# Attention and experts in one loop: gate banks, score banks, and the slots of the helpers moved

**Profiler page.** One profiled execution on the slowest core, in us unless ns is written; L12 is line 12 of the kernel. 1 busy time (PEld: TensorE's weight loads), 2 busy tenths in 40 slices (PEclk: granted clock), 3 DMA queues, 4 the chain that ended last, 5 costly groups with the idle time before them and its releaser, 6 DMA issues.

```text
span 1127.2 us, 17032 instructions
## 1 busy us (share of the span) xinstructions
PE 892.1 (79%) x5074; PEld 476.5 (42%) x5074; DVE 623.7 (55%) x1895; ACT 525.7 (47%) x1238; POOL 358.0 (32%) x460
## 2 busy tenths in 40 slices
PE   0778627787786888888888888888898888888875
PEld 0667501222222445445444545445455443334433
DVE  5666489666665555454544545545454556667312
ACT  1444400555554455444554445545454455556562
POOL 5344400644644122112222122211222213434454
PEclk9998955888988999899998999999999998889896
DMA  6677890568886412214122131322312226653442
GB/s 183 199 245 233 270 135 25 133 146 215 181 203 169 86 44 70 60 45 89 45 70 58 48 85 43 71 57 62 76 39 71 57 53 127 154 113 115 142 134 86
DMA packets 110949, 125.07 MB, mean 111 GB/s; under 512 B 30224, under 2 KB 87824, under 8 KB 110864
## 3 DMA queue, kind: packets, MB, share of 16 engines
q1 hardware_dynamic: 97680, 92.49, 34.5%
q0 software_dynamic: 8960, 27.34, 7.8%
q10 hardware_dynamic: 4224, 4.19, 1.2%
HBM read 71.35 MB, written 52.24 MB: 110 GB/s over the span
## 4 chain that ended last, share of the span: by engine, by line
PE 55%; DVE 9%; issue 7%; DMA 6%; ACT 4%; POOL 2%; SPq 1%; POOLq 0%; DVEq 0%; ACTq 0%
PE ps_gu L1082 12%; PE ps_o L1064 12%; PE ps_ring L1024 9%; PE ps_s L1050 9%; PE ps_x L1100 6%; DVE masked_out L917 3%; DMA slots_scratch<-rows,slot 3%; DVE neg_max L915 2%; PE ps_x L1094 2%; PE ps_x L1074 2%; DMA k_stack<-parts_scratch 2%; PE ps_gu L1130 1%; POOL slots_scratch L770 1%; DVE inner L979 1%; PE ps_ring L1034 1%
## 5 line engine op out<-in xcount | busy, mean ns | idle before, releaser
L896 ACT ACTIVATE prob<-ps_s 128x512 f32<-128x512 f32 (+3 forms) x768 | 359.6, 493 | 437.2 <-PE ps_s L1050 435.0
L917 DVE CUSTOM_DVE_ANT_0 masked_out<-ps_ring,mask_b 128x256 bf16<-128x256 f32 (+3 forms) x512 | 232.2, 488 | 178.9 <-PE ps_ring L1024 173.8
L1024 PE MATMUL ps_ring<-k_stack,q_stack 96*128 96x512 bf16 (+3 forms) x768 | 248.1, 358 | 59.6 <-DMA k_stack<-parts_scratch 30.4
L1050 PE MATMUL ps_s<-q_stack,k_stack 99*128 99x512 bf16 (+3 forms) x768 | 255.9, 348 | 1.4 <-ACT prob L896 0.8
L915 DVE TENSOR_REDUCE neg_max<-ps_ring 128x1 f32<-128x512 f32 x256 | 171.2, 689 | 149.7 <-PE ps_ring L1024 145.5
L1082 PE MATMUL ps_gu<-we,sx 128*128 x576 | 176.6, 402 | 44.7 <-DVE inner L979 37.8
L777 POOL DMA_INDIRECT y_scratch<-slot_out,slot_in x72 | 70.6, 980 | 332.1 <-ACT slot_out L859 312.6
L1064 PE MATMUL ps_o<-prob,v_ext 128*32 128x512 f32 (+3 forms) x1536 | 168.9, 514 | 3.0 <-ACT heads_out L837 1.6
L817 POOL TENSOR_SCALAR_AFFINE_SELECT prob<-prob 128x512 f32<-128x512 f32 x128 | 81.2, 639 | 222.3 <-ACT prob L896 221.4
L1024 PEld LDWEIGHTS ps_ring<-k_stack,q_stack 96*128 96x128 bf16 x768 | 72.8, 101 | 163.8 <-issue 48.6
L1082 PEld LDWEIGHTS ps_gu<-we,sx 128*128 128x128 f32 x576 | 100.4, 197 | 81.8 <-issue 65.5
(11 more groups left out here) (143 smaller groups left out, 1020.6 us busy)
## 6 DMA issues: line engine op xcount, KB each, us to landing
parts_scratch<-part SPq DMA_DIRECT2D x96, 128.0 KB, 2.9
q_stack<-parts_scratch SPq DMA_DIRECT2D x96, 128.0 KB, 3.5
k_stack<-parts_scratch SPq DMA_DIRECT2D x96, 128.0 KB, 3.8
slots_scratch<-we POOLq DMA_DIRECT2D x8, 1156.5 KB, 7.9
slot_in<-slots_scratch SPq DMA_DIRECT2D x72, 128.5 KB, 2.2
rows<-xn_scratch SPq DMA_DIRECT2D x32, 256.0 KB, 4.0
we<-y_scratch SPq DMA_DIRECT2D x32, 256.0 KB, 3.1
we<-in_x SPq DMA_DIRECT2D x8, 512.0 KB, 4.6
```

What stands on the lines that cost most here:

```text
L896: nc.scalar.activation(prob[:, s % P_SETS, h, :w], ps_s[:, U % S_BANKS, :w], ACT.Exp, scale=SCALE).then_inc(exp_done, 1)
L917: last = nc.vector.tensor_tensor_reduce(masked_out[:, slot, w * r:w * (r + 1)], src[:, r], m["mask_b"][:, SW - w:], -1.0, -MASKED, ALU.add ...
L1024: last = nc.tensor.matmul(ps_ring[:, slot, w * r:w * (r + 1)], q_stack[:PR, n % STACKS, h + r, P * j:P * (j + 1)], k_stack[:PR, n % STACKS ...
L1050: nc.tensor.matmul(ps_s[:, U % S_BANKS, :w], k_stack[:SR, n % STACKS, h, P * i:P * (i + 1)], q_stack[:SR, n % STACKS, h, first:first + w], ...
```

**Starting point.**

| | before |
|---|---|
| median of three runs | 1128.59 us |
| the profiled execution's own time | 1128.86 us |
| its span in the trace | 1127.2 us |
| TensorE busy | 892.1 us (79%) |
| VectorE busy | 623.7 us (55%) |
| ScalarE busy | 525.7 us (47%) |
| GpSimd busy | 358.0 us (32%) |
| mean granted clock of TensorE | 0.911 |

**Task.**

```python
x = L0_attn_idx                      # (4, 1024, 256) float32
xn = _layernorm(x)
# attention: 16 heads of 16, causal, over 1024 positions, 4 sequences
scores = jnp.einsum('bhqd,bhkd->bhqk', q, k) * scale
attn = jax.nn.softmax(jnp.where(causal, scores, -jnp.inf), axis=-1)
attn_out = merge_heads(jnp.einsum('bhqk,bhkd->bhqd', attn, v)) @ Wo + bo
# experts: 8 of 256 x 256 x 256, the two best of each token, weighted
for e in range(8):
    g = jnp.clip(silu(xn @ Wg[e]), -7.0, 7.0)
    ffn_out = ffn_out + ((g * (xn @ Wu[e])) @ Wd[e]) * w_e
out = x + attn_out + ffn_out
```

**Modification.**

`ps_gu` becomes two banks that the tiles use in turn, and the score banks go from three to two. The down product of a tile now writes its own gate bank (it was `ps_x`), so the turn of the next x waits for the copy of h and no more for the copy of y, and the up products wait for the copy of y of the tile two back and no more for the product of the tile before. The slots of a tile's actions are moved. The stacks of group n + 2 are all loaded at step 0 of group n for n below 12 (they were spread over steps 0 to 5); after that they are spread as before. In the output part the products, the sums and the stores come later behind their parts, and both output banks are gate banks.

```diff
-S_BANKS = 3
+S_BANKS = 2
+SPREAD_FROM = 12
-SLOT_LOAD, X_TURN, X_COPY = expert_slots(-1.6), expert_slots(0), expert_slots(0.06)
-UP = [expert_slots(v) for v in (0.25, 0.42, 0.59, 0.76)]
-GATE, SILU, INNER = expert_slots(0.82), expert_slots(0.92), expert_slots(1.05)
-H_TURN, H_COPY, DOWN = expert_slots(1.35), expert_slots(1.41), [expert_slots(v) for v in (1.66, 1.72)]
-Y_COPY, SEND = expert_slots(1.78), expert_slots(1.95)
+SLOT_LOAD, X_TURN, X_COPY = expert_slots(-1.3), expert_slots(0), expert_slots(0.05)
+UP = [expert_slots(v) for v in (0.3, 0.48, 0.66, 0.84)]
+GATE, SILU, INNER = expert_slots(0.88), expert_slots(1), expert_slots(1.12)
+H_TURN, H_COPY, DOWN = expert_slots(1.5), expert_slots(1.55), [expert_slots(v) for v in (1.8, 1.9)]
+Y_COPY, SEND = expert_slots(1.95), expert_slots(2.1)
 OUT_LOAD, OUT_FIRST, OUT_BIASED, OUT_PRE, OUT_TURN, OUT_HIGH = (out_slots(v) for v in (-9, -1, -1, 1, 0, 0.5))
-OUT_LOW, OUT_PROJECT, OUT_TWO, OUT_RESULT, OUT_STORE = (out_slots(v) for v in (1.5, 3, 4.5, 5, 6))
+OUT_LOW, OUT_PROJECT, OUT_TWO, OUT_RESULT, OUT_STORE = (out_slots(*v) for v in ((1.5, 1), (4.5, 1.7), (6, 2.7), (6.5, 3), (7.5, 4)))
# out_slots(after, last): `last` holds for the last eight tiles
-        ps_x, ps_gu = ps("ps_x", [P, SW]), ps("ps_gu", [P, SW])
-        ps_out = (ps_x, ps_gu)
+        ps_x, ps_gu = ps("ps_x", [P, SW]), ps("ps_gu", [P, 2, SW])
+        ps_out = (ps_gu[:, 0], ps_gu[:, 1])
# SyncE, the loop
-                    if s < len(Q_PARTS) and n < GROUPS - 2:
-                        wait(sp, scores_done, HG * (NS * n + s))
+                    if s == 0 and n < SPREAD_FROM:
+                        wait(sp, scores_done, HG * NS * n)
+                        for part in range(len(Q_PARTS)):
+                            load_stack(sp, m, parts_dram, n + 2, part)
+                    if s < len(Q_PARTS) and SPREAD_FROM <= n < GROUPS - 2:
+                        sp.wait_ge(scores_done, HG * (NS * n + s))
                         load_stack(sp, m, parts_dram, n + 2, s)
# ScalarE, VectorE: ps_gu -> ps_gu[:, k % 2] in gating, silus, products
-                nc.scalar.activation(y_out[:, k % MOE_RING], ps_x[:, :C], ACT.Copy, scale=0.5).then_inc(y_copied, 1)
+                nc.scalar.activation(y_out[:, k % MOE_RING], ps_gu[:, k % 2, :C], ACT.Copy, scale=0.5).then_inc(y_copied, 1)
# TensorE
             def turn_x(k):
-                wait(pe, y_copied, k - 1)
+                wait(pe, h_copied, k - 1)
             def up(k, i, e):
-                    wait(pe, inner_ready, k)
+                    wait(pe, y_copied, k - 1)
             def turn_h(k):
-                if k + 1 < MOE_TILES:
-                    pe.wait_ge(x_copied, k + 2)
-                else:
-                    pe.wait_ge(y_copied, k)
+                pe.wait_ge(x_copied, min(k + 2, MOE_TILES))
             def down(k, c, e):
-                last = nc.tensor.matmul(ps_x[:, :C], ...)
+                last = nc.tensor.matmul(ps_gu[:, k % 2, :C], ...)
-                        for j in [j for j in experts if j < k - 1]:
+                        for j in [j for j in experts if j < k - 2]:
```

More of the change, by code:

```diff
@@ L579, with out_slots @@
 OUT_GAP = (GROUP_COUNT * (GROUPS - 0.4) - FIRST_OUT) / (TILES - LAST_OUT)
[L582 to L586, removed]
-SLOT_LOAD, X_TURN, X_COPY = expert_slots(-1.6), expert_slots(0), expert_slots(0.06)
-UP = [expert_slots(v) for v in (0.25, 0.42, 0.59, 0.76)]
-GATE, SILU, INNER = expert_slots(0.82), expert_slots(0.92), expert_slots(1.05)
-H_TURN, H_COPY, DOWN = expert_slots(1.35), expert_slots(1.41), [expert_slots(v) for v in (1.66, 1.72)]
-Y_COPY, SEND = expert_slots(1.78), expert_slots(1.95)
+def out_slots(after, last=None):
+    last = after if last is None else last
+    return {**{slot_at(FIRST_OUT + OUT_GAP * t + 100 * after): t for t in range(TILES - LAST_OUT)},
+            **{slot_at(GROUP_COUNT * GROUPS - 120 * v + 100 * last): t
+               for t, v in enumerate((12, 9, 6, 3, 0, -2, -4, -6), TILES - LAST_OUT)}}
+SLOT_LOAD, X_TURN, X_COPY = expert_slots(-1.3), expert_slots(0), expert_slots(0.05)
[3 more added lines that the diff above has]
+Y_COPY, SEND = expert_slots(1.95), expert_slots(2.1)
 OUT_LOAD, OUT_FIRST, OUT_BIASED, OUT_PRE, OUT_TURN, OUT_HIGH = (out_slots(v) for v in (-9, -1, -1, 1, 0, 0.5))
-OUT_LOW, OUT_PROJECT, OUT_TWO, OUT_RESULT, OUT_STORE = (out_slots(v) for v in (1.5, 3, 4.5, 5, 6))
+OUT_LOW, OUT_PROJECT, OUT_TWO, OUT_RESULT, OUT_STORE = (out_slots(*v) for v in ((1.5, 1), (4.5, 1.7), (6, 2.7), (6.5, 3), (7.5, 4)))
 def core_phase(nc, m, a, parts_dram, xn_dram, slots_dram, attn_dram, y_dram, out):
@@ L847, in gating @@
                 wait(act, silu_ready, k)
-                nc.scalar.activation(gate[:], ps_gu[:, :I], ACT.Tanh, scale=0.5).then_inc(gate_ready, 1)
+                nc.scalar.activation(gate[:], ps_gu[:, k % 2, :I], ACT.Tanh, scale=0.5).then_inc(gate_ready, 1)
             def copy_h(k):
@@ L972, in silus @@
                 wait(dve, inner_ready, k)
-                nc.vector.scalar_tensor_tensor(out=silu[:], in0=gate[:], scalar=1.0, in1=ps_gu[:, :I],
+                nc.vector.scalar_tensor_tensor(out=silu[:], in0=gate[:], scalar=1.0, in1=ps_gu[:, k % 2, :I],
                                                op0=ALU.add, op1=ALU.mult).then_inc(silu_ready, 1)
@@ L978, in products @@
                 wait(dve, h_turned, k - 1)
-                nc.vector.scalar_tensor_tensor(out=inner[:, k % 2], in0=silu[:], scalar=2 * LIMIT, in1=ps_gu[:, I:],
+                nc.vector.scalar_tensor_tensor(out=inner[:, k % 2], in0=silu[:], scalar=2 * LIMIT, in1=ps_gu[:, k % 2, I:],
                                                op0=ALU.min, op1=ALU.mult).then_inc(inner_ready, 1)
@@ L1080, in up @@
                     pe.wait_ge(x_copied, k + 1)
-                    wait(pe, inner_ready, k)
-                last = nc.tensor.matmul(ps_gu[:, I * side:I * (side + 1)], xt[:, k % 2, c], w_moe[:, e, c, I * side:I * (side + 1)],
+                    wait(pe, y_copied, k - 1)
+                last = nc.tensor.matmul(ps_gu[:, k % 2, I * side:I * (side + 1)], xt[:, k % 2, c], w_moe[:, e, c, I * side:I * (side + 1)],
                                         start=c == 0, stop=c == KC - 1)
@@ L1099, in down @@
                     pe.wait_ge(h_copied, k + 1)
-                last = nc.tensor.matmul(ps_x[:, :C], ht[:, k % 2, c], w_moe[:, e, c, 2 * I:], start=c == 0, stop=c == KC - 1)
+                last = nc.tensor.matmul(ps_gu[:, k % 2, :C], ht[:, k % 2, c], w_moe[:, e, c, 2 * I:], start=c == 0, stop=c == KC - 1)
                 if c == KC - 1:
```

**Forecast.** The prediction took TensorE to bound the kernel while expert tiles pass. It summed 1128.6 - 73.7 (37.8 + 20.2 + 8.4 + 7.3) + 16 + 12 to about 1083 us, with a range of 1062 to 1112 us.

**Effect.** The edit saved 4.9% of the run time.

The changed kernel took 1070.6 us (median of four runs, 1070.34 to 1077.05), the kernel before 1127.28 us (median of four, 1122.26 to 1131.12): a ratio of 0.9513, 95% interval 0.946 to 0.9566. It is faster by 56.7 us, 4.9%. The profiled execution took 1070.41 us, its span is 1068.8 us, and the mean granted clock of TensorE rose from 0.911 to 0.931.

What follows compares the result with a forecast made beforehand.

Steps and rivals of the forecast that it cites:

- 7.7 of 60 us: While expert tiles pass: TensorE's idle time in a 60 us window, claimed to lie on the path.
- 37.8 us for the bank: Before the up products: waits for the previous tile's product still reading the one gate bank, 37.8 us, to be removed.
- 20.2 us for y: Before the turn of x: waits for the copy of y out of the shared bank, 20.2 us, to be removed.
- 12 us coming back as short latencies: Elsewhere in the kernel: some 12 us of the removed waits were to return as waits for short latencies.
- the loss of the third score bank costs some 16 us: At weight loads of scores: with two banks they wait for a later exponential, adding some 16 us.
- the ring of maxima: In the score steps: row maxima have only two banks, claimed to pace a slot nearly as tightly as the scores will.
- half of the 31.7 us: At weight loads of scores, which already wait 31.7 us for an exponential: half was taken as new waits, some 16 us.
- The rival: In each of 192 steps TensorE loses one 0.60 us exponential: 115 us, about 1170 us total; slower by over 1%: chance 0.07.
- the work itself stays the same: Whole kernel: the change was to remove waits and leave the work unchanged, so no term was put down for it.
- the one wait of 8.4 us: At the attention stack loads: loading early should end one wait of 8.4 us.
- most of 7.3 us: In the output part: later output products should end most of 7.3 us of waits; the sum counts 7.3 us.

**Why the prediction was right, and what it missed.**

The main cause is the second gate bank. With only the wait that a single gate bank makes put back into the changed kernel, the time rose from 1070.6 to 1105.4 us, and groups 4 to 11 (where the expert tiles pass) from 509.5 to 548.0 us. By the medians that is 35 of the 57 us, by the ratios to the kernel before (0.9768 against 0.9513) 29 of 55 us, in both over half. The second part is the later slots of the output products: with the old ones the kernel took 1086.8 us (ratio 0.9612), and groups 12 to 14, 130.4 us after the change, were as long as before, 144.2 us.

- **That TensorE bounds the stretch and its waits lie on the path: right.** The prediction took the idle time of TensorE while expert tiles pass, 7.7 of 60 us, as time that could be won, and put it down to one gate bank and to y in the x bank. Both waits are gone from the trace after.
- **That the removed waits add up, 37.8 us for the bank and 20.2 us for y, with 12 us coming back as short latencies: the terms were mis-sized, both ways.** In groups 4 to 11 the 58.0 us removed brought 30.2 us less idle time, so about 28 us came back in other waits of the chain: 22.0 us for `inner` before the turn of h (3.2 us before), 8.1 us for the copied x (6.9 us before), 4.0 us for a late slot load. The waits aren't independent either: with the gate wait alone back, the stretch was only 6.0 us shorter than in the kernel before, though the copy of y no longer held anything. Here TensorE, which runs its program in order, went from about half of the removed time straight into the next waits.
- **That the loss of the third score bank costs some 16 us: mis-sized, nothing of it can be measured.** Two score banks in the kernel before gave a ratio of 0.9997 (0.9952 to 1.0042), though TensorE's waits for exponentials rose from 0.8 to 8.3 us over the whole trace. The prediction had the argument (the ring of maxima has two banks already, and a maximum takes 0.69 us against 0.60 us for an exponential) and then priced it by half of the 31.7 us that weight loads waited, behind products still running. After the change TensorE waited 12.3 us for exponentials, 2.5 us of it in groups 4 to 11; no run shows what these waits cost in the changed kernel. The rival, an exponential lost in each of 192 steps, 115 us in all, fell with it. The two terms together, 16 + 12 us, equal the 28 us of waits that came back in groups 4 to 11, but that is luck: they came from other places than the prediction named.
- **That the work itself stays the same: true of the instructions, not of their time.** This was missing from the sum, although the row that the prediction read its idle time from shows a granted clock of 0.93. It is the largest reason why the time came out 12 us below the 1083 us predicted; the others are the two terms below, 6.6 us more (13.9 against 7.3) and 6.8 us less (1.6 against 8.4) than put down, and 2.7 us lost at the end of the kernel. TensorE's busy time for the same 2758 products fell by 14.3 us in groups 4 to 11, while 34.1 us at 1.2 GHz before became none. Not all of it need be the clock, since busy time moves with the slots too: with the old slots of the expert tiles it was 5.5 us less at the same clock of 1.00. That the falls cost time is shown by another kernel: filling part of the idle time of the kernel before with two score banks with 128 products that nothing reads cut its time at the lower clock there from 41.0 to 10.2 us, the stretch by 14.1 us and the kernel from 1131.9 to 1119.1 us. The Trainium skill, "TensorE: Matmul & The Clock Gate", section "Terms", puts the penalty at the time below full clock times (1 - K/N), which is half of it; as an estimate by that page the 34.1 us cost 17 us, and the 14.3 us of this trace agree roughly.
- **That the early loads of the attention stacks save the one wait of 8.4 us: wrong in effect.** The waits were 30.4 us in groups 0 to 3, most of them ahead of the window that the prediction looked at, and they went away, yet these groups were only 1.6 us shorter than before. With the loads spread as before the changed kernel took 1068.7 us, no slower. Beside it the early loads gained 5.6 us in groups 0 to 3, where TensorE now waits 8.7 us for masks, and lost 6.2 us in groups 4 to 11, where slot loads now land up to 10.7 us after their issue (3.8 us with spread loads).
- **That the later output products save most of 7.3 us: right in kind, too small.** They are worth 13.8 us in groups 12 to 14 (5.6 us idle and 8.2 us busy time, as the clock rose from 0.93 to 0.97) and cost 2.3 us in the last group and the tail.

The moved slots of the expert tiles, which the prediction counted on for slack, are worth nothing measurable: with the old slots and the new banks the kernel took 1072.2 us (ratio to before 0.9469, interval 0.9414 to 0.9524).

What stays open: the copy of y was not put back into the x bank alone, so how the two bank moves share their joint gain is known from one side only; what two score banks cost in the changed kernel; and groups with the same 9.2 us of idle time had 10.2 us at the lower clock in one case and none in the next, which no run here explains.

**What to carry to other kernels.**

Where an in-order engine bounds a stretch, a bank that one unit must leave before the next may enter is worth a second bank, and the bank to take it from is one whose removal leaves the same pace: compare the time of its reader with that of the other double-buffered reader in the same loop, not the waits of weight loads that hide behind running products. Sum the removed waits, then expect a part of them back as the next waits of the chain (here about half, 28 of 58.0 us); and look in the windows by stretch whether the granted clock is below 1.00 there, because idle time that goes may take the low clock with it, which here was worth up to half as much again (14.3 us of busy time beside 30.2 us of idle time). Loads that are issued earlier are not free: look at the small loads that the same engine issues behind them (here one that landed after at most 3.8 us took up to 10.7 us).

**What the runs showed of the hardware.**

- The granted clock fell though no single gap was long. Ahead of the fall at 468.3 us the longest was 1.32 us, but TensorE had been busy only 1.31 of 3.4 us; ahead of all ten falls in groups 4 to 11 of the kernel before stood a wait of 1.3 or 1.4 us. The Trainium skill, "TensorE: Matmul & The Clock Gate", section "HAM oscillation — how this bites in real kernels", tells of a like oscillation in a kernel that waits on a DMA before every tile; here it went with waits of 1.1 to 1.4 us on other engines' reads of two PSUM banks. The change ended it for all of groups 4 to 11 (34.1 us at the lower level before, none after), and the wait for one of the two banks, put back alone, brought back 27.3 us.
- Adding products that nothing reads, 24.6 us of busy time, made a kernel faster by 13 us (1131.9 to 1119.1 us): its time at the lower clock in groups 4 to 11 went from 41.0 to 10.2 us.
- Two neighbouring groups with the same products and the same idle time (9.2 and 9.3 us) took 72.2 and 67.5 us, at a mean clock of 0.93 and 1.00. The runs of one kernel differ in the same way: with two score banks the kernel before took 1123.3 us at a mean clock of 0.924 and 1139.5 us at 0.909. The changed kernel with the old output slots had 10.2 us at the lower clock in group 4 of its trace, where the changed kernel itself and the one with spread loads had none.
